# Dividing the attention sums on DVE between two 32x32-block turns, and splitting the height and width products by 32 weight columns

**Trace summary.** The page is one execution under the profiler, slowest core; times in us unless marked ns, Lnnn a source line. Parts: engine busy times, 40 slices in busy tenths (PEclk is TensorE's granted clock), DMA queues, the critical chain, the costliest instruction groups (busy, mean ns, idle before and its releaser), DMA issues.

```text
span 1690.8 us, 33646 instructions
## 1 busy us (share of the span) xinstructions
PE 1556.5 (92%) x14470; PEld 1203.1 (71%) x14470; DVE 769.3 (46%) x1918; ACT 531.1 (31%) x820; POOL 152.6 (9%) x189
## 2 busy tenths in 40 slices
PE   6989999999999999999899999998999999899898
PEld 4667767777777777777777679985666666666566
DVE  4243435433455343445544434224644553564553
ACT  1223232233232323332232331113443343343342
POOL 1000001000001000000022201031120020000000
PEclk9799999999999999999999999999999899899999
DMA  9500000000000000000000336750000000000000
GB/s 287 234 2 1 1 1 1 2 2 1 1 1 2 2 2 1 1 2 1 2 20 17 126 98 193 204 156 12 1 20 10 1 20 1 10 1 1 10 1 10
DMA packets 28694, 61.72 MB, mean 37 GB/s; under 512 B 4473, under 2 KB 20828, under 8 KB 26915
## 3 DMA queue, kind: packets, MB, share of 16 engines
q1 hardware_dynamic: 19860, 49.45, 9.3%
q0 software_dynamic: 3072, 6.30, 1.3%
q10 hardware_dynamic: 5616, 3.84, 0.7%
HBM read 37.74 MB, written 21.82 MB: 35 GB/s over the span
## 4 chain that ended last, share of the span: by engine, by line
PE 77%; DVE 14%; ACT 4%; issue 2%; SPq 1%; DMA 1%; POOL 0%; ACTq 0%; DVEq 0%; POOLq 0%
PE ps L542 65%; DVE neg L1670 7%; PE ps L770 3%; ACT ring L1162 2%; PE ps L659 2%; PE ps L717 2%; PE ps L614 1%; DVE neg L1668 1%; PE ps L602 1%; PE ps L573 1%; PE ps L985 1%; DVE neg L1667 1%; DVE qm L1683 1%; DVE att L1579 1%; DVE moms L1733 1%
## 5 line engine op out<-in xcount | busy, mean ns | idle before, releaser
L1162 ACT ACTIVATE ring<-ps 128x1024 f32<-128x1024 f32 (+1 forms) x240 | 232.9, 981 | 363.3 <-PE ps L542 304.0
L1670 DVE TENSOR_REDUCE neg<-ps 128x4 f32<-128x1024 f32 x192 | 234.8, 1224 | 227.8 <-PE ps L542 227.8
L542 PE MATMUL ps<-kz,qt 32*128 32x256 f32 x1152 | 161.7, 405 | 28.2 <-DVE neg L1670 12.9
L542 PE MATMUL ps<-qm,kz 32*128 32x256 f32 x1152 | 160.4, 404 | 2.1 <-ACT ring L1162 1.1
L542 PEld LDWEIGHTS ps<-kz,qt 32*128 32x128 f32 x1152 | 90.6, 186 | 66.6 <-DVE neg L1670 31.4
L542 PE MATMUL ps<-ident 128*128 128x256 f32 x392 | 123.1, 411 | 10.5 <-DMA lw<-in_lw 9.9
L1441 POOL TENSOR_TENSOR rstds<-ves,nhalf 128x2 f32<-128x2 f32 x56 | 39.5, 705 | 1027.1 <-DVE ves L1740 1027.1
L542 PE MATMUL ps<-rw,relt 32*128 32x256 f32 (+1 forms) x864 | 119.1, 376 | 0.7 <-ACT xt L1205 0.7
L542 PE MATMUL ps<-ring,v 128*32 128x256 f32 (+1 forms) x1536 | 102.2, 376 | 7.0 <-ACT ring L1162 7.0
L542 PEld LDWEIGHTS ps<-qm,kz 32*128 32x128 f32 x1152 | 89.3, 186 | 22.0 <-issue 11.2
L542 PE MATMUL ps<-xt,lw 97*128 97x256 f32 x416 | 100.9, 394 | 3.5 <-DVE xp L1781 1.4
(11 more groups left out here) (285 smaller groups left out, 2720.0 us busy)
## 6 DMA issues: line engine op xcount, KB each, us to landing
rw<-in_moe SPq DMA_DIRECT2D x39, 384.0 KB, 3.7
rows_by_expert<-late SPq DMA_DIRECT2D x8, 1536.0 KB, 21.5
rw<-rows_by_expert SPq DMA_DIRECT2D x39, 96.0 KB, 3.0
rows_by_expert<-zone ACTq DMA_DIRECT2D x39, 96.0 KB, 3.7
lw<-in_moe SPq DMA_DIRECT2D x1, 1920.0 KB
out<-xall SPq DMA_DIRECT2D x4, 384.0 KB, 2.6
lw<-in_lw SPq DMA_DIRECT2D x2, 720.0 KB
fc<-in_fc SPq DMA_DIRECT2D x2, 576.0 KB
```

Source lines behind the costliest of these rows:

```text
L542: return pe.matmul(o, w, m, start=start, stop=stop)
L1162: act.activation(dst, src, ACT.Exp).then_inc(*q.adds("exp_done"))
L1670: ins = dve.tensor_reduce(at, ps[:, b:b + 2, :].rearrange("p j (f k) -> p j f k", f=2), AX.X, ALU.max, negate=True)
```

**Starting point.**

| what | value |
|---|---|
| time, median of 3 | 1695.72 us |
| span of the profiled execution | 1690.8 us |
| time of the runs, lowest to highest | 1690.93 to 1696.3 us |
| TensorE (PE) busy | 1556.5 us, 92% |
| TensorE weight loads (PEld) busy | 1203.1 us, 71% |
| DVE busy | 769.3 us, 46% |
| ACT busy | 531.1 us, 31% |
| chain that ended last | PE 77%, DVE 14%, ACT 4% |

**Computes.**

```python
# every layer
attn = softmax(scores)                       # per head, 256 x 256
out = einsum('bqk,bkd->bqd', attn, v)
out = out.transpose(...).reshape(B, N, D) @ w_proj + b_proj
# L0 and L1: added to the scores
rel_h = einsum('bhwc,hkc->bhwk', q, Rh)
rel_w = einsum('bhwc,wkc->bhwk', q, Rw)
```

**Change tried.** TensorE's transposes around the division and ACT's two copies go. DVE turns the values' sums in 32x32 blocks from PSUM, takes the reciprocals, multiplies into a packed layout (two heads to a block of 32, the third quad alone in the second half), and turns that in 32x32 blocks into the projection's weights' side. The projection's weights lie in the matching order over 128 rows. For L0 alone ACT still copies the sums, to undo the windows' order, into a tile that is free then. The next run's first T, V or W on TensorE waits until the sums have been read. The third quad's sums and the shift exchange halves of bank 5. The plan strings stay as they are; the chains have one step less. Each height or width product becomes four, one per 32 weight columns, all 128 rows each.

```diff
-                        last = pe.matmul(o[:, :, k, :], rwt[:, at % l.rel, :], qi[:, :, at, :],
-                                         start=k == 0, stop=True, skip_group_check=True)
+                        for j in range(QH):
+                            r = slice(32 * j, 32 * j + 32)
+                            last = pe.matmul(o[r, :, k, :], rwt[:, at % l.rel, r], qi[:, :, at, :],
+                                             start=k == 0, stop=True, skip_group_check=True)
...
                 def piece(kind, k):
+                    if kind in "TVW" and not taken:
+                        if q.runs:
+                            pe.wait_ge(*q.next("at_ready"))
+                        q.runs += 1
+                        taken.append(kind)
...
-            def back(q, im, free):
+            def back(q, free):
+                yield
                 if free == "after qkv":
                     pe.wait_ge(*q.next("v_ready"))
                 elif free:
                     pe.wait_ge(*q.next(free))
-                pe.wait_ge(*q.next("at_ready"))
-                for i in range(2):
-                    for s in range(QUADS):
-                        last = pe.transpose(ps[:, 6 + i, s * 128:(s + 1) * 128], ou[:, s, i * 128:(i + 1) * 128],
-                                            ident[:, :])
-                last.then_inc(*q.adds("back_mm"))
-                yield
+            def attended(q):
                 pe.wait_ge(*q.next("div_done"))
-                flip(q, att, 0)
-                yield
-                pe.wait_ge(*q.next("xt_ready"))
...
             def project(q, l, im):
-                        last = mm(ps[:, 6, i * D:(i + 1) * D], xt[:, c, t0:t0 + 128], wp[:, LAYERS.index(l), c, :],
-                                  c == 0, c == 1)
+                        last = mm(ps[:, 6, i * D:(i + 1) * D], att[:, c, i * 128:(i + 1) * 128],
+                                  wp[:, LAYERS.index(l), c, :], c == 0, c == 1)
...
-            def divide(q):
-                dve.wait_ge(*q.next("back_mm"))
-                z = ps[:, 6:8, 0:QUADS * 128].rearrange("p i (h d) -> p i h d", h=HEADS)
+            def divide(q, l, im):
+                if l.pad:
+                    dve.wait_ge(*q.next("at_ready"))
+                    q.passed("pv_mm", QUADS)
+                    values, read = relt[:, im, :, :].rearrange("p s t -> p (s t)"), "ou_free"
+                else:
+                    dve.wait_ge(*q.next("pv_mm", QUADS))
+                    values, read = ps[:, 4:6, :].rearrange("p b k -> p (b k)")[:, 0:QUADS * NTOK], "at_ready"
+                turned_in = tokens_b if l in (L3, L4) else tokens_a
+                dve.transpose(turned_in, values).then_inc(*q.adds(read))
+                dve.wait_ge(*q.own(read))
+                z = turned_in.rearrange("p (s t d) -> p s t d", s=QUADS, d=32)
                 dve.reciprocal(rsum[:, :, :], z[:, :, :, HD]).then_inc(*q.adds("dve_step"))
                 dve.wait_ge(*q.own("dve_step"))
-                dve.tensor_tensor(att[:, :, 0:D].rearrange("p i (h d) -> p i h d", h=HEADS), z[:, :, :, 0:HD],
-                                  rsum[:, :, :].unsqueeze(3).to_broadcast([128, 2, HEADS, HD]),
-                                  ALU.mult).then_inc(*q.adds("div_done"))
+                share_of = rsum[:, :, :].unsqueeze(3).to_broadcast([128, QUADS, 8, HD])
+                packed = heads_of[:, :, :].rearrange("p c (t g d) -> p c g t d", t=8, g=2)
+                dve.tensor_tensor(packed[:, 0], z[:, 0:2, :, 0:HD], share_of[:, 0:2], ALU.mult)
+                dve.tensor_tensor(packed[:, 1, 0], z[:, 2, :, 0:HD], share_of[:, 2], ALU.mult)\
+                    .then_inc(*q.adds("dve_step"))
+                dve.wait_ge(*q.own("dve_step"))
+                dve.transpose(att[:, :, :].rearrange("p c t -> p (c t)"), heads_of[:, :, :].rearrange("p c t -> p (c t)"))\
+                    .then_inc(*q.adds("div_done"))
```

More of the change, by code:

```diff
@@ L146, in __init__ @@
         self.base = dict(self.seen)
+        self.runs = 0
         self.stage(0, 0)
@@ L196 @@
          "v_ready", "q_mm", "k_mm", "q_ready", "k_ready", "rel_mm", "rows_set", "half_kept", "strips_ready", "packed", "n_var", "n_rstd", "n_rows", "n_turned", "n_xt0",
-         "n_xt1", "sc_mm", "max_done", "neg_mm", "shift_done", "st_mm", "exp_done", "pv_mm", "at_ready", "back_mm",
+         "n_xt1", "sc_mm", "max_done", "neg_mm", "shift_done", "st_mm", "exp_done", "pv_mm", "at_ready", "ou_free",
          "div_done", "proj_mm", "fc1_mm", "h_ready", "fc2_mm", "stat_ready", "stat_mm", "gate_mm", "gate_in",
@@ L203 @@
            "n_k_ready", "n_v_ready", "sc_mm", "max_done", "neg_mm", "shift_done", "st_mm", "exp_done",
-           "pv_mm", "at_ready", "back_mm", "div_done", "proj_mm", "ffn2_mm", "fc1_mm", "h_ready", "gate_mm", "gate_in",
+           "pv_mm", "at_ready", "div_done", "proj_mm", "ffn2_mm", "fc1_mm", "h_ready", "gate_mm", "gate_in",
            "gate_exp", "choice_in", "choice_mm", "side_free", "turn_end", "waited"]
@@ L313, in program @@
         xn = sb("xn", 128, TT, D + 1)
-        ou = sb("ou", 128, QUADS, NTOK)
-        att = sb("att", 128, 2, D + 1)
+        heads_of = sb("heads_of", 128, 2, NTOK)
+        att = sb("att", 128, 2, NTOK)
         xt = sb("xt", CH + 1, 2, T)
@@ L347, in program @@
         rrun = sb("rrun", 128, E2)
-        rsum = sb("rsum", 128, 2, HEADS)
+        rsum = sb("rsum", 128, QUADS, 8)
         p4 = sb("p4", 128, 2, E3)
@@ L386, in program @@
         lw = sb("lw", 128, max(3 * 2 * WL, E2 * 4 * D))
-        wp = sb("wp", CH + 1, len(LAYERS), 2, D)
+        wp = sb("wp", 128, len(LAYERS), 2, D)
         late = sb("late", 128, 4 * WL)
@@ L424, in program @@
         fc2 = sb("fc2", 128, NM, D)
+        tokens_a, tokens_b = zone[:, 0:QUADS * NTOK], qn[:, :, :].rearrange("p s t -> p (s t)")
         n2, n3 = 2 * MLP, 2 * MLP + NM * 2 * D
@@ L428, in program @@
         ffn2 = rw[:, n2:n3].rearrange("p (m f n) -> p m f n", m=NM, f=2)
-        ffn2a = rw[0:CH + 1, n3:n3 + 4 * D].rearrange("p (c f n) -> p c f n", c=2, f=2)
+        ffn2a = rw[:, n3:n3 + 4 * D].rearrange("p (c f n) -> p c f n", c=2, f=2)
         cols = sb("cols", CH + 1, 2, 4)
@@ L658, in shift @@
                     for half in range(2):
-                        last = pe.transpose(ps[:, 5, half * 128:half * 128 + 128], neg[:, l.noted[s], half, :], ident[:, :])
+                        last = pe.transpose(ps[:, 5, NTOK + half * 128:NTOK + half * 128 + 128], neg[:, l.noted[s], half, :],
+                                            ident[:, :])
                     last.then_inc(*q.adds("neg_mm"))
@@ L665, in values @@
                         pe.wait_ge(*q.to("exp_done", l.per * (s + 1)))
-                    bank, t0 = (4, s * NTOK) if s < 2 else (5, NTOK)
+                    bank, t0 = (4, s * NTOK) if s < 2 else (5, 0)
                     for k in range(2):
@@ L683, in warm @@
                     elif len(valued) == 2:
-                        fill(ps[:, 5, NTOK:T])
+                        fill(ps[:, 5, 0:NTOK])
                     else:
                         fill(ps[:, 2, 0:NTOK])
+                taken = []
                 def piece(kind, k):
+                    if kind in "TVW" and not taken:
[3 more added lines that the diff above has]
+                        taken.append(kind)
                     if kind == "S":
@@ L805, in project @@
                 for i in range(2):
-                    t0 = im * NTOK + i * 128
                     for c in range(2):
-                        last = mm(ps[:, 6, i * D:(i + 1) * D], xt[:, c, t0:t0 + 128], wp[:, LAYERS.index(l), c, :],
-                                  c == 0, c == 1)
+                        last = mm(ps[:, 6, i * D:(i + 1) * D], att[:, c, i * 128:(i + 1) * 128],
+                                  wp[:, LAYERS.index(l), c, :], c == 0, c == 1)
                 last.then_inc(*q.adds("proj_mm"))
@@ L849, in chain_a1 @@
             def chain_a1(q, im):
-                yield from back(q, im, "after qkv")
+                yield from back(q, "after qkv")
+                attended(q)
                 yield from project(q, L0, im)
@@ L908, in chain_a3 @@
             def chain_a3(q, im):
-                yield from back(q, im, "after qkv" if im == 0 or q.turn < TURNS - 1 else None)
+                yield from back(q, "after qkv" if im == 0 or q.turn < TURNS - 1 else None)
+                attended(q)
                 yield from project(q, L2, im)
@@ L981, in back @@
                     pe.wait_ge(*q.next(free))
-                pe.wait_ge(*q.next("at_ready"))
-                for i in range(2):
-                    for s in range(QUADS):
-                        last = pe.transpose(ps[:, 6 + i, s * 128:(s + 1) * 128], ou[:, s, i * 128:(i + 1) * 128],
-                                            ident[:, :])
-                last.then_inc(*q.adds("back_mm"))
-                yield
+            def attended(q):
                 pe.wait_ge(*q.next("div_done"))
```

(64 more changed lines are left out.)

**Predicted.** The prediction took TensorE to bound the kernel and summed 1695.7 - 61.6 (transposes) - 15 (height and width products) + 60 (new waits) to about 1679 us, 8 in 10 between 1655 and 1705.

**After the run.** Slower: a run takes 10.3% more time than it did.

The changed kernel takes 1867.14 us (median of four runs, 1863.47 to 1872.53) beside 1695.73 us for the kernel before: ratio 1.1027, 95% interval 1.0993 to 1.1061. It is 171 us slower.

What follows compares the result with a forecast made beforehand.

Steps and rivals of the forecast that it cites:

- TensorE bounds the kernel, so what is taken from it is gained: Whole kernel: TensorE busy 92% of the span, 77% of the last chain; dropping the division's transposes takes off 61.6 us.
- The price of DVE's work: In the division, DVE's transposes, reciprocal and products were estimated at 2.7 us, 1.8 us more than before, 40 times.
- 1.3 to 1.7 us of new wait per run, 52 to 68 us, so the division comes out about even: At each run's division, new wait from DVE's longer work, set against 61.6 us of TensorE transposes removed.
- Some 15 us from the height and width products: Sixty-four 32-column loads at 20 to 28 ns replace 1.97 us: 0.2 to 0.7 us less per group, 32 groups.
- The way to a slower time that was named: DVE's turns at half the assumed rate, or later maxima delaying exponents: 1719 us; chance of slower 0.21.

**Why the prediction was wrong.**

**The main cause.** The new division keeps DVE busy for 2.70 us at a place where TensorE soon needs DVE, and the chains were left one step short, so that TensorE meets the projection, and DVE the residual, one piece too early. With nothing but the lost step given back, the changed kernel fell from 1867 to 1754 us: 113 us are the order. With nothing but 1.69 us of needless turns on DVE added to each division of the kernel before (the new division adds 1.84 us), that rose from 1698 to 1791 us: 93 us are the length. Both act in two ways. TensorE idles longer, and behind the waits it works at a lower clock: the length made 42.5 us of idle time and 57.6 us of slower work, the lost step 62.5 and 49.6 us, in the profiled executions. Against them stand 25 us that the split products gain alone (1698 to 1673 us), and, as what is left by difference between these runs, 1791 - 25 - 1754 = 12 us for the transposes and copies that went, with the cost of TensorE's new wait until the sums have been read already taken off. That last share was not run by itself, takes the shares as adding up, and is hardly more than the 5 to 7 us by which the intervals leave each of these times open.

**"TensorE bounds the kernel, so what is taken from it is gained."** This failed. 61.6 us of transposes were taken away, and the difference above leaves some 12 us of gain. In the stretch at 90 us the six transposes of the sums ran from 90.4 to 91.3 us, while DVE was at a maximum that the division had to follow: without them TensorE reaches the wait earlier and waits longer. That this holds for the whole kernel is argued, not shown; for it speaks that, with DVE's division nearly equally long and the steps in their old places, TensorE's idle time is 203.8 us without the transposes and 176.8 us with them. A TensorE that is busy 92% of the span can still be held by another engine in just the stretch that is changed.

**The price of DVE's work** was right: 2.7 us estimated, 973 + 304 + 425 + 283 + 711 ns measured, 2.70 us. The Trainium skill, "Vector Engine (DVE) Microarchitecture Reference", section 3.8, says that the block transposition sustains an element per cycle and lane; the trace fits it, 768 elements in 968 to 973 ns and 512 in 711, 1.00 to 1.02 ns for each one more, though no run shows how long a cycle is.

**"1.3 to 1.7 us of new wait per run, 52 to 68 us, so the division comes out about even."** This is the step that failed most. The wait that DVE's length makes was not sized too small: with only DVE's division made longer, TensorE's idle time rose by 42.5 us. Two terms were missing. First, the clock: behind such waits the granted clock stands at 0.50, the lower of TensorE's two levels, while TensorE works on; in one run of L1 it waited for 1.84 us and then worked for some 5.8 us at 0.50. With only the division made longer this slower work cost 57.6 us, more than the waits.

In the changed kernel TensorE's busy time rose by 41 us though 61.6 us of transposes and 60.2 - 28.4 = 31.8 us of height and width products went, so the rest of TensorE's work took 134.5 us longer; the projection's products went from 350 to 478 ns, while those of the routed mixture, at a clock of 1.00, kept their 76.2 us. Read in windows of 0.5 us, TensorE is busy at the lower level for 72 us in all in the kernel before and for 319 us in the changed one; if work there goes at half the speed, the clock makes some 123 of the 134.5 us (an estimate). Idle time rose by 132 us. So in the profiled spans 132 + 134.5 - 61.6 - 31.8 = 173 us, which is the whole difference (1863.9 - 1690.8). With products of no use filled into the waits the mean clock came back from 0.908 to 0.947, TensorE's other work ran 70 us shorter, and the time fell by 43 us. The Trainium skill, "TensorE: Matmul & The Clock Gate", section "HAM oscillation", describes this pattern for waits for a DMA, each burst of products behind a wait beginning cold; the trace agrees with the pattern, with the 0.50 behind a wait for DVE of 1.84 us.

Second, the order. That the chains have one step less was known from the diff, and the prediction gave it no price. TensorE came to the projection one piece of scores earlier and waited up to 3.4 us for the quotients (44.5 us in all; 8.3 us with the step given back). On DVE the residual and the moments moved ahead of the shift's result, and in one run TensorE waited 2.3 us for it, 0.6 us with the step given back. ACT's order changed too: it loaded its function tables 45 times instead of 37, 1.28 us each, and TensorE's waits for the exponents were 23.4 us in all, 13.6 us with the step given back. That step moves the projection and everything behind it together; which of them costs most was not separated.

**"Some 15 us from the height and width products."** The mechanism was right, the size too small. The loads of 32 columns were priced at 20 to 28 ns by those in the products with the values; 64 of them take 0.75 us, 12 ns each, so a group gives up 1.2 us and not 0.2 to 0.7. Alone the split makes 25 us of its 39; beside the new division it makes some 10 (1877 us without it, 1867 with it, two intervals that overlap).

**The way to a slower time that was named**, one more microsecond of delay in 40 runs and 1719 us, pointed the right way: the delayed maxima were part of it. Its size was a seventh: 23 us above the time before, where 171 were measured, since it too counted waits alone.

**What to carry to other kernels.**

Work moved from the busiest engine to an idle one is priced by where the busiest engine next waits for that one, not by the idle engine's free time: here 1.69 us more of DVE in 40 places cost 93 us, and 61.6 us of removed TensorE work left a gain of some 12 us, by difference. When a change takes a step out of a chain that is played against a fixed plan, put an empty step in its place or plan anew; here that was worth 113 us of 1867. And price a new wait of TensorE twice, once for the wait and once for the slow clock behind it: here 42.5 and 57.6 us.

**What the runs showed of the hardware.**

Sixty-four weight loads of 128 rows by 32 columns, four neighbours to different columns of the array, pass in 0.75 us, where 16 loads of 128 columns, the same weights, take 1.97 us. Going by the columns alone, as the Trainium skill ("TensorE: Matmul & The Clock Gate", section "LDWEIGHTS") gives the time of a load, both would take the same; one load is recorded with 110 ns, so some nine of them overlap. The same page of the Trainium skill, section "Part 3: Packing small matmuls — row/col tiling", lets loads overlap with running products only where the rows differ; here the 64 loads and their 64 products start at the same time and pass in 0.75 and 0.89 us, all with the same 128 rows, and the measurement decides.

A wait of 1.84 us on TensorE, with one of 1.31 us shortly before it, was followed by some 5.8 us at a granted clock of 0.50, although TensorE then worked without a break.
